# Expert numbers signalled on their own, two gathered blocks turned by ScalarE, the output table at block 7, and a tail of 1, 2, 3 and 3 groups

### What does this kernel compute?

```python
def _L1_ffn_ref(x, ...):
    h = _ln(x, ln1_g, ln1_b).reshape(T, D)
    logits = (h @ Wr) @ codebook.T / TEMP
    vals, idx = jax.lax.top_k(jax.nn.softmax(logits, axis=-1), 2)
    w = vals / jnp.sum(vals, axis=-1, keepdims=True)
    combine = jnp.zeros((T, E), x.dtype).at[jnp.arange(T)[:, None], idx].set(w)
    eh = jax.nn.silu(jnp.einsum('td,edf->tef', h, W1) + b1)      # 128 -> 512, 64 experts
    eo = jnp.einsum('tef,efd->ted', eh, W2) + b2
    moe = jnp.einsum('te,ted->td', combine, eo)
    shared = (jax.nn.silu(h @ Ws1 + bs1) @ Ws2 + bs2) * SHARED_SCALE
    hmoe = (moe + shared).reshape(B, S, D)
    f = _ln(hmoe, ffln_g, ffln_b)
    f = jax.nn.silu(f @ Wf1 + bf1) @ Wf2 + bf2
    return x + hmoe + f
```

### Which lines change?

The product that yields the expert numbers moves to another bank and, with the one for the offsets, signals ahead of the four bias products, so that ACT copies both before it waits for the biases. ACT takes the first two gathered pieces in place of DVE. The output table is made at block 7 instead of block 2, and ACT's 18 multiplications for it are put behind the Silu of blocks 0 to 5, three at a time, instead of ahead of block 0. The tail's nine groups go in chunks of 1, 2, 3 and 3 instead of 2, 2, 2 and 3, and the count given to the filler products ahead of the tail rises from 16 to 18.

```diff
--- before.py
+++ after.py
@@ -34,7 +34,8 @@
 NBLK = E1 + 2 * N // CAP
 U = 8
 PEEL = 2
-TABLE_AT = 2
+TABLE_AT = 7
+TAKEN = 2
 PARTS = 3
 RING = 4
 NCOL = (NBLK // U + 1) * U
@@ -46,7 +47,7 @@
 NP = NG * 128
 NJ = 2 * NG
 NCH = -(-2 * N // 128)
-TAIL = [(0, 2), (2, 4), (4, 6), (6, NG)]
+TAIL = [(0, 1), (1, 3), (3, 6), (6, NG)]
 
 SQRT_GUESS = 1597463007.0 - 2.0 ** 22 - 2.0 ** 30
 
@@ -726,8 +727,8 @@
             behind(pad_b, tri_dn).then_inc(s["slt_ps"], 1)
 
             pe.wait_ge(s["obks"], 1)
-            mm(PS[0:1, 3, 400:400 + NCOL], vec(V_E, E1), obk[:, 1, :], start=True, stop=True)
-            mm(PS[0:1, 2, 400:400 + NCOL], vec(V_ONE, E1), obk[:, 2, :], start=True, stop=True)
+            mm(PS[0:1, 2, 300:300 + NCOL], vec(V_E, E1), obk[:, 1, :], start=True, stop=True)
+            mm(PS[0:1, 2, 400:400 + NCOL], vec(V_ONE, E1), obk[:, 2, :], start=True, stop=True).then_inc(s["blk_ps"], 1)
             for c in range(4):
                 last = mm(PS[:, 3, c * NCOL:(c + 1) * NCOL], b1all[:, c * 128:(c + 1) * 128], obk[:, 1, :], start=True, stop=True)
             last.then_inc(s["blk_ps"], 1)
@@ -775,7 +776,7 @@
             pe_trips = pe.value_load(trips[0:1, 0:1], min_val=PEEL + 1, max_val=NBLK // U)
             pe.sem_inc(s["y_ps"], U)
             pe.wait_ge(s["slt_rd"], 2)
-            pe.wait_ge(s["sh_sb"], 3)
+            pe.wait_ge(s["front_sb"], 3)
             turn(0)
             for b in range(PEEL * U):
                 if b >= RING:
@@ -789,13 +790,15 @@
                 if b + 1 < NCH:
                     turn(b + 1)
                 pe.wait_ge(s[f"w_in{b % U}"], 16 * (b // U + 1))
-                if b < NCH:
-                    pe.wait_ge(s["t_sb"], b + 1)
+                if b < TAKEN:
+                    pe.wait_ge(s["front_sb"], 3 + b + 1)
+                elif b < NCH:
+                    pe.wait_ge(s["t_sb"], b + 1 - TAKEN)
                 first(b % U, slice(b, b + 1))
                 if b >= 2:
                     pe.wait_ge(s["hss"], b - 1 + RING)
                     second((b - 2) % U)
-            pe.wait_ge(s["t_sb"], NCH)
+            pe.wait_ge(s["t_sb"], NCH - TAKEN)
             with pe.Fori(PEEL, pe_trips) as it:
                 for j in range(U):
                     pe.wait_ge(s[f"w_in{j}"], it * 16 + 16)
@@ -828,7 +831,7 @@
             pe.wait_ge(s["moe2_in"], 32)
             pe.wait_ge(s["ysbs"], pe_trips * U + RING)
 
-            keep_warm(7, 16)
+            keep_warm(7, 18)
 
             def turn_back(c):
 
@@ -1023,8 +1026,9 @@
             for k in range(3, SH_EARLY):
                 shared_silu(k)
             act.wait_ge(s["blk_ps"], 1)
-            nc.scalar.activation(bexp[:, :], PS[0:1, 3, 400:400 + NCOL], ACT.Copy).then_inc(s["blks"], 1)
+            nc.scalar.activation(bexp[:, :], PS[0:1, 2, 300:300 + NCOL], ACT.Copy).then_inc(s["blks"], 1)
             nc.scalar.activation(offs[:, :], PS[0:1, 2, 400:400 + NCOL], ACT.Copy).then_inc(s["blks"], 1)
+            act.wait_ge(s["blk_ps"], 2)
             nc.scalar.activation(b1blk[:, :, :].rearrange("p c i -> p (c i)"), PS[:, 3, 0:4 * NCOL], ACT.Copy)\
                 .then_inc(s["blks"], 1)
             for k in range(SH_EARLY, 2 * NC):
@@ -1036,11 +1040,20 @@
                 r = rows(hi - 1)
                 act.wait_ge(s["sh_ps"], g + 1)
                 nc.scalar.activation(base2[0:r, lo:hi, :], PS[0:r, g, 0:(hi - lo) * D].rearrange("p (b d) -> p b d", d=D),
-                                     ACT.Copy).then_inc(s["sh_sb"], 1)
-            act.wait_ge(s["ohps"], 1)
-            for j in range(NJ):
-                last = nc.scalar.activation(ohQ[:, j, :], ohQ[:, j, :], ACT.Copy, scale=signed[:, j:j + 1])
-            last.then_inc(s["ohps"], 1)
+                                     ACT.Copy).then_inc(s["front_sb"], 1)
+            for c in range(TAKEN):
+                act.wait_ge(s["t_ps"], c + 1)
+                nc.scalar.activation(xTs[:, 128 * c:128 * c + 128], PS[:, 4 + (c - 1) % RING, 0:128], ACT.Identity,
+                                     scale=col(G1), bias=col(B1)).then_inc(s["front_sb"], 1)
+
+            def numbered(part):
+
+                if part == 0:
+                    act.wait_ge(s["ohps"], 1)
+                for j in range(part * NJ // 6, (part + 1) * NJ // 6):
+                    last = nc.scalar.activation(ohQ[:, j, :], ohQ[:, j, :], ACT.Copy, scale=signed[:, j:j + 1])
+                if part == 5:
+                    last.then_inc(s["ohps"], 1)
 
             act.wait_ge(s["blks"], 4)
             act_trips = act.value_load(trips[0:1, 0:1], min_val=PEEL + 1, max_val=NBLK // U)
@@ -1059,6 +1072,8 @@
             for b in range(PEEL * U):
                 act.wait_ge(s["hps"], b + 1)
                 squash(b % U)
+                if b < 6:
+                    numbered(b)
                 if b >= 2:
                     act.wait_ge(s["y_ps"], b - 1 + U)
                     leave((b - 2) % U, ysb if b - 2 < U else ysb2)
@@ -1487,9 +1502,8 @@
                                     ALU.add).then_inc(s["resb"], 1)
 
             v.memset(xTs[:, 2 * N:2 * N + CAP], 0.0)
-            take(0)
             for b in range(PEEL * U):
-                if b + 1 < NCH:
+                if TAKEN <= b + 1 < NCH:
                     take(b + 1)
                 if b == TABLE_AT:
                     decode()
```

More of the change, by code:

```diff
@@ L170 @@
 s1_ps s1s cmbs cmb_ps cmb_sb sh_ps tabs_in blk_ps blks tab_ps tabs ids slt_rd
-ohps tabp_ps tabp sh_sb
+ohps tabp_ps tabp front_sb
 w_in0 w_in1 w_in2 w_in3 w_in4 w_in5 w_in6 w_in7
```

### What does the profiler show before the change?

One profiled execution on the slowest core, in us unless ns is written; L12 is line 12 of the kernel. 1 busy time (PEld: TensorE's weight loads), 2 busy tenths in 40 slices (PEclk: granted clock), 3 DMA queues, 4 the chain that ended last, 5 costly groups with the idle time before them and its releaser, 6 DMA issues.

```text
span 300.3 us, 5553 instructions
## 1 busy us (share of the span) xinstructions
PE 261.0 (87%) x1686; PEld 221.8 (74%) x1687; DVE 177.6 (59%) x464; ACT 127.5 (42%) x321; POOL 133.3 (44%) x146
## 2 busy tenths in 40 slices
PE   8948958682999999998599699999999999895985
PEld 8827636461987895466359499999999999883874
DVE  2497699338849635479799466843433344148830
ACT  4052846662265235125121734444455544403552
POOL 0291021599994000009506757777666555601200
PEclk9976977998799999999857999999999999997799
DMA  7920000000000000002246878888989884050001
GB/s 268 416 79 1 0 1 0 0 2 0 0 0 0 2 0 2 1 0 72 64 138 239 304 251 280 301 283 287 312 310 314 307 309 147 17 143 3 17 26 30
DMA packets 17503, 37.01 MB, mean 123 GB/s; under 512 B 2879, under 2 KB 9414, under 8 KB 17226
## 3 DMA queue, kind: packets, MB, share of 16 engines
q1 hardware_dynamic: 13706, 32.99, 32.4%
q0 software_dynamic: 2080, 2.15, 2.4%
q10 hardware_dynamic: 1696, 1.61, 1.6%
HBM read 34.06 MB, written 4.74 MB: 129 GB/s over the span
## 4 chain that ended last, share of the span: by engine, by line
PE 58%; DVE 24%; ACT 7%; DMA 6%; issue 4%; ACTq 1%; DVEq 0%; POOLq 0%; POOL 0%
PE PS L770 14%; PE PS L763 14%; DMA ssm<-in_ssm 3%; PE PS L451 3%; PE PS L851 3%; PE PS L859 3%; DVE kern L1292 2%; PE PS L641 1%; PE PS L479 1%; ACT R L1042 1%; PE PS L562 1%; PE PS L653 1%; PE PS L648 1%; PE PS L655 1%; DMA moe_out_rows<-R,ixs 1%
## 5 line engine op out<-in xcount | busy, mean ns | idle before, releaser
L1454 DVE TENSOR_TENSOR R<-PS,b1blk 128x512 f32<-128x512 f32 x48 | 33.2, 691 | 42.0 <-PE PS L763 42.0
L763 PE MATMUL PS<-R 128*128 x384 | 51.3, 276 | 2.5 <-DVE R L1448 1.7
L770 PE MATMUL PS<-R 128*128 128x128 f32 x384 | 50.7, 275 | 0.6 <-ACT R L1055 0.6
L1055 ACT ACTIVATE R<-R 128x512 f32<-128x512 f32 x48 | 30.1, 630 | 46.5 <-DVE R L1454 46.5
L763 PEld LDWEIGHTS PS<-R 128*128 128x128 f32 x384 | 46.7, 192 | 3.4 <-issue 3.2
L770 PEld LDWEIGHTS PS<-R 128*128 128x128 f32 x384 | 46.6, 192 | 0.8 <-ACT R L1055 0.8
L1681 POOL DMA_INDIRECT moe_out_rows<-R,ixs x32 | 31.4, 981 | 21.3 <-ACT R L1051 13.8
L1676 POOL DMA_INDIRECT R<-moe_rows,tabd x17 | 19.7, 1157 | 20.2 <-DVE tabd L1436 12.5
L451 PE MATMUL PS<-cst 128*128 128x256 f32 x102 | 28.4, 429 | 0.0
L451 PEld LDWEIGHTS PS<-cst 128*128 128x128 f32 x102 | 21.9, 219 | 4.4 <-issue 1.0
L1650 POOL TENSOR_TENSOR R<-R 128x1024 f32<-128x1024 f32 x8 | 20.6, 2609 | 0.1
(11 more groups left out here) (352 smaller groups left out, 524.6 us busy)
## 6 DMA issues: line engine op xcount, KB each, us to landing
R<-in_experts_w SPq DMA_DIRECT2D x48, 512.0 KB, 4.7
R<-in_L_ffn_W SPq DMA_DIRECT2D x2, 1024.0 KB, 11.4
R<-in_patches SPq DMA_DIRECT2D x2, 512.0 KB, 6.2
cst<-in_constants SPq DMA_DIRECT2D x1, 725.0 KB, 8.4
moe_rows<-R SPq DMA_DIRECT2D x1, 520.0 KB
residual_rows<-R SPq DMA_DIRECT2D x1, 520.0 KB
R<-in_tok_weights ACTq DMA_DIRECT2D x1, 512.0 KB, 4.2
RF<-in_L_ffn_Wf SPq DMA_DIRECT2D x2, 256.0 KB, 2.9
```

The source lines that it names most:

```text
L763: last = mm(PS[:, j % RING, c * CAP:(c + 1) * CAP], ring[j][:, c * 128:(c + 1) * 128], xTs[:, bass.ds(begin, CAP)], start=True, stop=True)
L770: last = mm(PS[:, 4 + j % RING, 128:256], hs[:, j % RING, c * CAP:(c + 1) * CAP], ring[j][:, F1 + c * D:F1 + (c + 1) * D], start=c == 0, s ...
L1055: nc.scalar.activation(hs[:, j % RING, :], hpre[:, j % RING, :], ACT.Silu).then_inc(s["hss"], 1)
L1454: v.tensor_tensor(hpre[:, j % RING, :].rearrange("p (c q) -> p c q", c=4), PS[:, j % RING, :].rearrange("p (c q) -> p c q", c=4), bias, AL ...
```

### How long did it take before?

| what | value |
|---|---|
| time, median of 3 runs | 299.94 us (299.69 to 300.56) |
| the profiled execution's own time | 302.12 us |
| its span in the profile | 300.3 us |
| mean granted clock of TensorE, share of full speed | 0.926 |
| PE busy | 261.0 us (87%) |
| DVE, ACT, POOL busy | 177.6, 127.5, 133.3 us |
| chain that ended last, by engine | PE 58%, DVE 24%, ACT 7%, DMA 6% |

### Did it help?

Change in run time: +1.1%.

The changed kernel takes 302.55 us (median of 20 runs, 300.91 to 304.92) against 299.71 us of the kernel before (median of 20, 299.05 to 301.27) on the same chip: a ratio of 1.0106, 95% interval 1.0084 to 1.0129. It is about 3 us slower, where 1.5 us faster was forecast. Some executions of a kernel fall into a slower state and are left out of the ratios, so that a ratio need not be the quotient of the two medians beside it.

A forecast was written before the change was run, and what follows sets the result against it. PE was taken to bound the blocks, with the gathers setting when it can start them. Block 4's gain of 2.7 us less 1.19 us for the table left 1.5 us, tail zero: 299.94 - 1.5 = 298.4 us, range 296.4 to 300.4.

The forecast's parts named there:

- the price of the moved product: At block 7, where PE is the bound: the table product, moved from block 2, has to be paid there, 1.19 us.
- gathers that land 2 us sooner, so that block 4 gains 2.7 us: Before block 4: gathers land about 2 us sooner because weight transfers sharing their queues start 1.9 us earlier; gain about 2.7 us.
- the piece that the prediction named: The gathered piece that PE turns right before block 4; POOL waited 1.38 us for its landing, up to 176.01 us.
- the two kinds in one queue: Before block 4: weight transfers share the queues with the gathers, so starting them 1.9 us earlier brings the gathers sooner.
- block 0 no longer wait 1.68 us for DVE: At block 0: ACT takes the first two gathered pieces, so the wait of 1.68 us for DVE goes.
- the tail: After the last expert product: gain 1.2 us if the clock stays up, lose 0.8 us if it falls; counted as zero.
- the feared fall of the clock in the second chunk: In the tail: the small first chunk leaves PE idle about 2 us, so the clock may fall; lose 0.8 us.
- strongest way to the other side: Gathers land as before, front gains 0.7 us, table costs 1.19 us, second tail chunk at half clock 0.8 us: 301.2 us.

### Why was the prediction wrong?

There is one trace of the kernel before, two of the changed kernel, and one of each variant. All are lined up where DVE starts its last operation on the table of the experts (`obk`), at 150.26 us before and at 147.78 us in the first trace of the changed kernel; "after the expert table" counts from there.

**The main cause.** Moving the output table from block 2 to block 7 is the largest part of the loss. It costs 2.3 us among the blocks in every trace, and with the table alone put back the loss of 1.0% goes (302.69 us for the changed kernel and 299.27 us with the table back, beside 299.63 us of the kernel before on the same chip; a first comparison, on a chip whose times spread more, gave 1.0046 of the kernel before with an interval of 0.9989 to 1.0103). At block 2 the product of 1.2 us lay ahead of gathers that PE would have had to wait for: in the kernel before, PE turns the sixth piece 25.90 us after the expert table, and its gather had landed only at 25.75, as a wait of POOL shows. At block 7 PE has no idle time: before, it is busy throughout from 178 to 186 us. The second part, by two comparisons on different chips, is ACT's taking of the first two pieces: about 0.8%, of which the traces show 1.0 us in the front. The new tail gives about 0.6% back.

**A step that failed: the price of the moved product.** The prediction took 1.19 us, the product's own time. From block 4 to the last expert product every trace with the table at block 7 takes 85.33 to 85.49 us, and every one with it at block 2 takes 83.02 to 83.15 us. So the move costs 2.3 us there, twice the forecast. Start to start, the blocks show where: block 6 to block 7 takes 3.16 us instead of 1.89, and nearly all of the 1.27 us more is the product. Block 5 to 6 takes 2.43 us instead of 1.90, and 8 to 9 takes 2.37 instead of 1.89. These two, 1.0 us together, weren't in the sum. The first products of blocks 5, 6 and 7 before:

```profile
178.76 1.06 PE L763 MATMUL PS<-R 128*128 x8
...
180.66 1.06 PE L763 MATMUL PS<-R 128*128 x8
...
182.55 1.06 PE L763 MATMUL PS<-R 128*128 x8
```

The same three in the changed kernel's timeline (L764), with the rows of ACT and PE ahead of block 6:

```profile
177.03 0.63 ACT L1068 ACTIVATE R<-R 128x512 f32<-128x512 f32 x1 [0.94 <-DVE R L1469]
...
177.10 1.06 PE L764 MATMUL PS<-R 128*128 x8
...
177.56 0.87 ACT L1054 ACTIVATE R<-R,ids 128x88 f16<-128x88 f16 x3
...
178.34 0.26 ACT L1064 ACTIVATE R<-PS 128x128 f32<-128x128 f32 x1
...
178.89 0.27 PE L758 MATMUL PS<-cst,R 128*128 128x128 f32 x1
...
179.53 1.15 PE L764 MATMUL PS<-R 128*128 x8 [0.36 <-issue]
...
182.69 1.06 PE L764 MATMUL PS<-R 128*128 x8
```

ACT puts three multiplications (L1054) between the Silu (L1068) and the copy of an older result (L1064), and PE may start block 6 only when that copy has been made. The copy ends at 178.60 us. PE then turns the next piece, and its products begin at 179.53 us, behind an idle 0.36 us that the profile puts down to issue; in the program the instruction that reads the block's offset stands behind the same wait. At block 9 the six operations of the table's decoding on DVE delay a Silu, and through it a copy, in the same way. That the copies are the link is read from the order of the rows; only the whole move was undone in a run.

**The step that missed by most: gathers that land 2 us sooner, so that block 4 gains 2.7 us.** The weight transfers did start 1.9 us sooner, but most pieces came later. By the turns of PE the third came 18.79 us after the expert table instead of at most 18.19, by the waits of POOL the fourth came at 21.63 instead of at most 21.00 and the fifth at 24.06 instead of 23.38, and only the sixth, which is the piece that the prediction named, was 0.4 us or more sooner. It no longer mattered: PE came to block 4 only at 27.33 us, after the late pieces and two slow blocks. POOL issues its gathers when the table for gathering is ready, and that part wasn't changed: the first leaves 9.02 to 9.06 us after the expert table in all eleven traces. Nor does the profile show the two kinds in one queue, as the prediction had it: by their sizes its page has the weights in q1 (33 MB) and the rows that POOL moves in q0 (2.15 MB). What the early weights did was to run beside the third gather: where they started early it was turned after 18.8 to 19.8 us (six traces, without the one in which a filler product delayed it), where they started late after 17.8 to 18.2 us (four). In the time this doesn't show: with the table back, the expert numbers signalled early and late gave 0.9991 and 1.0017 of the kernel before, with intervals that overlap.

The prediction also had block 0 no longer wait 1.68 us for DVE. It waits 1.34 us for ACT instead, and where the products ahead of it ran at about the same clock it starts 0.5 us sooner (16.73 us after the expert table instead of 17.20).

**What the sum left out: PE's clock in the front.** In both traces of the changed kernel PE waits 1.1 to 2.4 us at a time for one or two gathers, and after that it ran at the lower of its two levels (1.2 instead of 2.4 GHz): granted clock 0.58 and 0.57 over stretches of 4 us where the kernel before has 1.00, and eight products take up to 2.07 us instead of 1.06 to 1.15. Filler products on PE in both waits brought the clock back to 1.00. With a filler in one wait alone the kernel measured 1.0027 of the kernel before, on another chip, against 1.0106 without. Not all of this is the front: behind the last expert product both traces with fillers take 36.8 us, those of the changed kernel 38.4 and 37.8. Instead of 2.7 us of gain, block 4 started 0.8 us late in the quicker trace of the changed kernel and 3.1 us late in the other; with one or two fillers it was 1.1 and 0.8 us late, no better than the quicker one. The missing table product isn't needed for this: with the table back at block 2 the clock fell too, in all three traces (block 2's products take 1.86, 1.85 and 2.07 us), and it stayed up in the kernel before, with the old tail and with the new.

The change that those kernels have in common with the changed one is ACT's two takes. With the table and the signal put back, so that of the change only the takes and the tail are left, the kernel measured 1.0017 (0.9985 to 1.0049) of the kernel before; the kernel before with the new tail alone measured 0.9939 (0.9907 to 0.9971), on another chip. By this comparison the takes cost about 0.8%, where the prediction counted on a gain.

The Trainium skill's "TensorE: Matmul & The Clock Gate" (Part 1: The HAM clock gate) says that the clock is gated by how busy the array has lately been, at one of two levels, and that how many products run slow at a kernel's start differs from run to run. The traces agree in the two levels (eight products take 2.07 or 1.06 us) and in the difference: over the first 50 us the granted clock is 0.93 in one trace of the changed kernel and 0.90 in the other, and in the front block 1 was the first slow one in one and block 2 in the other.

**What was right, and counted too low: the tail.** The prediction gave the tail zero, as a gain of 1.2 us and a loss of 0.8 us that cancel. The new tail alone in the kernel before measured 0.9939, 1.5 us by the medians and 1.8 us by the ratio. The filler bridges to the first chunk, and the feared fall of the clock in the second chunk came in one trace of nine. From the last expert product to the end of the span the two traces of the changed kernel take 2.0 and 2.6 us less than the kernel before. Putting the old tail back into the changed kernel showed no such gain (1.0108 against 1.0106); why is open.

**The account.** The mean of the two traces of the changed kernel against the kernel before: to block 4 +1.9 us ((27.33 + 29.56) / 2 - 26.51) where -2.7 was forecast, block 4 to the last product +2.3 us where +1.2 was forecast, the rest -2.3 us where 0 was forecast, together +1.9 us; the medians differ by 2.84 us. The 0.9 us that is missing lies within what single traces of one kernel differ by (1.5 us between these two). The prediction's strongest way to the other side had the right mechanism in part, the gathers that land when they did and the table that must be paid, and its 301.2 us was the nearer number; it lacked the late copies and the clock in the front, and its slow second chunk of the tail didn't come in these traces, so that the nearness is in part luck.

What stays open: how the takes cost what they cost. The rows show a longer wait of PE ahead of the table product (1.26 us instead of 0.68) and the lower clock behind it, but no run separates the two, and the two kernels compared ran on different chips.

### What carries over to other kernels?

Work in a wait can be free where it lies; moved to a stretch in which that engine has no idle time it cost its full length here (1.27 us for a product of 1.18), and another 1.0 us, read as the other engines' pieces of it that then stood ahead of copies which the busy engine waits for. Before making the start of a stretch earlier, find what its second and third steps wait for: here gathers, which the change didn't bring sooner, so that an earlier first block only made the wait longer. And look at TensorE's granted clock on either side of such a wait: fillers in both waits kept it up here, while the table product in its old place didn't once ACT took the first pieces.

### What did the runs show of the hardware that was not expected?

- The third gather takes POOL 3.14 to 3.15 us to issue, against 1.00 us for most others, in every trace, while DVE does a 16-bit compare of 2.56 us. Rows of the changed kernel:

```profile
158.37 1.00 POOL L1690 DMA_INDIRECT R<-moe_rows,tabd  x1 [0.31 <-issue]
...
159.39 2.56 DVE L1453 TENSOR_TENSOR R<-iot,slotb 128x2304 f16<-128x2304 f16 x1
...
159.68 3.14 POOL L1690 DMA_INDIRECT R<-moe_rows,tabd  x1 [0.30 <-issue]
```

  The Trainium skill's "DMA: Bandwidth & Descriptors" (SWDGE vs HWDGE vs iDMA) says that POOL writes its descriptors into memory from which DVE's two-port mode locks it out. The rows agree in that the two overlap; that the compare is the reason isn't shown, as no run took it away.

- What PE did before its clock fell in the front. In the changed kernel with the expert numbers signalled together with the bias products again, PE had done block 1 at full speed (1.15 us), waited 1.90 us, turned one piece, and then ran three groups of products at 2.07, 1.92 and 1.66 us. In the tail 1.63 to 1.65 us of idle PE ahead of the second chunk did no such thing in five traces and did it in one.

- With filler products on PE in the front the last scattered rows were known to have landed 4.0 us after the last expert product, in both traces with fillers, against 5.0 to 5.9 us in the nine others. That is 1 us and more of the time, and what links the two isn't known.
